# Projections, second normalisation's turn and first feed-forward product one head slot later in a two-layer block of sixteen heads

## The chip, the cores and the metric

The kernel runs on one NeuronCore of a Trainium2 chip. Its engines each have an instruction stream of their own and meet through semaphores: TensorE (PE, matmuls and transposes), VectorE (DVE), ScalarE (ACT), GpSimd (POOL) and SyncE (SP), which here only issues DMAs. The metric is the device time of one execution in microseconds (us), the median of several.

## What is computed

Two layers on x of 16 x 256 x 256, float32. The first is a conditioned mixture of eight experts with two experts chosen for each token. The second is an attention block with a feed-forward, and it is the part that the change touches:

```python
x = _ln(src) * (1.0 + scale) + shift
q = (x @ Wq + bq).reshape(B, S, N_HEAD, HEAD_DIM).transpose(0, 2, 1, 3)
k = (x @ Wk + bk)...            # 16 heads of 16
v = (x @ Wv + bv)...
scores = jnp.einsum('bhqd,bhkd->bhqk', q / math.sqrt(HEAD_DIM), k)
scores = scores + attention_bias
scores = jnp.where(src_mask, -jnp.inf, scores.astype(jnp.float32))
probs = jax.nn.softmax(scores, axis=-1).astype(v.dtype)
ctx = jnp.einsum('bhqk,bhkd->bhqd', probs, v)
x = x + (ctx @ Wo + bo)
h = _ln(x) * g2 + beta2
ff = _gelu2(h @ W1 + b1) @ W2 + b2
return x + ff
```

## The kernel before

The first 690 us or so route the tokens and run the experts in tiles of 128 tokens; the change leaves them alone. Then comes `transformer`, a pipeline over the 16 batch elements. Each engine has a function `step(n, par)` that is written out for n from -2 to 2 and from 13 to 17 and run in a hardware loop for the steps between, two steps (n odd, then n even) to a pass of the loop. Within a step `for h in range(H)` goes over sixteen slots, one for each head. There is no scheduler: the order of the calls in each engine's `step` is the order in which that engine issues them, and an engine that waits for a semaphore holds back all that is behind it.

A step n does three things at once:

- attention of element n. In slot h TensorE does `scores(h + 2)` (mask and scores into one of two banks `ps_s`, lines 1244 and 1246) and `turn_probs(h)` (transposes of the exponentials into one of two banks `ps_p`, line 1258). VectorE does `minimum(h + 1)` (line 1459: bias added, row minimum), ScalarE `exponentials(h + 1)` (line 1158) and the copy of the turned probabilities `take_probT(h)` (line 1164; four of the sixteen are VectorE's, line 1465). In slots 1, 5, 9 and 13 TensorE also weighs the values of four heads (`weigh`, line 1274).
- the projections of element n + 1: TensorE `turn_x`, `query_or_key` (line 1326), `values` (line 1334); ScalarE `modulate` (line 1171; it waits for `wo_done`, the output product of n - 1, whose residual lies in the same buffer) and `upper` (line 1178: the high part of query or key); VectorE `lower` (line 1489: the low part) and `take_values` (line 1497). SyncE sends both parts to memory (`send_parts`) and brings them back rearranged as stacks with 16 DMAs (`bring_stacks`); `scores` of element n + 1 begin in slot 14 and wait for the stacks.
- the second half of element n - 1: TensorE `output` (slot 4), `turn_h` (line 1344), `feed_up` (line 1359, four products) and `feed_down` (line 1369, slots 12 to 15; the first waits for all `take_up` and two `lower_gelu`, the second for all four `lower_gelu`). VectorE `residual`, `moments`, `normalise2` (line 1527), `split_hT` (lines 1533 and 1535), `take_up` (line 1542), `gelu` (line 1549), `prepare_sum` (line 1521); ScalarE `take_hT` (line 1190), `tanh` (line 1197), `upper_gelu` (line 1203); GpSimd `lower_gelu` (line 1117), and, for other elements, `gather`, `take_mask` (line 1124).

The key product and the values share a bank, `ps_g[0]`, with others; the values wait for `k_split`, that is for both halves of the key taken out of it, and `turn_h` waits in the same way for the query's in `ps_g[1]`. VectorE's combining of element n + 2 (`combine_first`, `combine_second`, `input_moments`, line 1425 on) has slots 12 to 14.

Of the kernel before, what the change touches and what calls it, by code (L numbers as in the profile page):

```python
# [82 lines left out]
def exists(n):  # L83

    return not isinstance(n, int) or 0 <= n < B
# [850 lines left out]
def transformer(nc, ctx, io, keep):  # L936
# [205 lines left out]
    def _(act):  # L1142
# [62 lines left out]
        def step(n, par):  # L1205
            for h in range(H):
                ahead, head = neighbour(n, h, 1)
                if exists(n - 1) and 8 <= h < 12:
                    tanh(n - 1, h - 8)
                if exists(ahead):  # L1210
                    exponentials(ahead, head, par if head else 1 - par)
                if exists(n) and by_scalar(h):
                    take_probT(n, h)
                if h == 2 and exists(n - 1):
                    take_ctx(n - 1, 1)
                if h == 10 and exists(n):
                    take_ctx(n, 0)
                if isinstance(n, int) and n == 0 and h == 8:
                    act.wait_ge(sem("setup_done"), 2)
                if exists(n + 1):  # L1220
                    if h == 3:
                        modulate(n + 1, 1 - par)
                    if h == 4:
                        upper(n + 1, "q", 1, q_b)
                    if h == 5:
                        upper(n + 1, "k", 0, vec[:, K_B:K_B + C])
                if exists(n - 1):
                    if h == 6:
                        take_hT(n - 1)
                    if 8 <= h < 12:  # L1230
                        upper_gelu(n - 1, h - 8)

        act.wait_ge(sem("setup_done"), 1)
        entries(act, step)
# [2 lines left out]
    def _(pe):  # L1237
# [136 lines left out]
        def step(n, par):  # L1374
            for h in range(H):
# [14 lines left out]
                if exists(n + 1):  # L1390
                    if h == 2:
                        turn_x(n + 1)
                    if h == 4:
                        query_or_key(n + 1, 1 - par, "q", wq, 1)
                    if h == 5:
                        query_or_key(n + 1, 1 - par, "k", wk, 0)
                if exists(n - 1) and h == 6:
                    turn_h(n - 1)
                if exists(n + 1) and h == 6:
                    values(n + 1, 1 - par)  # L1400
                if exists(n - 1):
                    if 7 <= h < 11:
                        feed_up(n - 1, h - 7)
                    if h >= 12:
                        feed_down(n - 1, h - 12)
                if h % GROUP == 1:
# [8 lines left out]
    def _(dve):  # L1415
# [165 lines left out]
        def step(n, par):  # L1581
# [3 lines left out]
            for h in range(H):  # L1585
# [7 lines left out]
                if exists(n - 1):  # L1593
# [6 lines left out]
                        moments(n - 1)  # L1600
                    if h == 5:
                        normalise2(n - 1)
                    if 8 <= h < 12:
                        gelu(n - 1, h - 8)
                    if 7 <= h < 11:
                        take_up(n - 1, h - 7)
                    if h == 7:
                        prepare_sum(n - 1)
                if exists(n + 1):
                    if h == 0 and not (isinstance(n, int) and n == -1):  # L1610
                        normalise(n + 1)
                    if h == 5:
                        lower(n + 1, "q", 1, q_b)
                    if h == 6:
                        if isinstance(n, int) and n == -1:
                            dve.wait_ge(sem("v_zeroed"), 2)
                        lower(n + 1, "k", 0, vec[:, K_B:K_B + C])
                if h == 6 and exists(n - 1):
                    split_hT(n - 1)
                if h == 6 and exists(n + 1):  # L1620
                    take_values(n + 1, 1 - par)
                if exists(n + 2):
                    if h == 12:
# [108 lines left out]
```

## Time and profile before

| | us |
|---|---|
| median of 3 runs | 1543.02 (1540.45 to 1543.23) |
| profiled execution | 1540.95, its span 1539.2 |
| TensorE matmuls busy | 1305.6, 85% of the span |
| TensorE weight loads | 1126.9, 73% |
| VectorE | 1207.3, 78% |
| ScalarE | 979.0, 64% |
| GpSimd | 722.3, 47% |
| mean granted TensorE clock | 0.967 |

The chain that ended last has TensorE with 29% of the span, ScalarE and VectorE with 8% each and 7% "issue". The steps 1 to 14 of the transformer take 46 to 55 us each. In the rows below, a row of the order of time gives the start, the duration, engine, line, operation, output and inputs, count, and in brackets the idle time ahead of it and what ended that; matmuls are pipelined, so the distance of two starts is what one costs the next, not its duration. Step 6 is the one from 1013.5 to 1060.3 us, and slot 4 of it begins with the turn at 1022.73.

### The profile page before, as it was taken

The numbers are of one execution on the slowest core, as the hardware profiler recorded it, in microseconds if no ns is written. First come the engines' busy times: TensorE is split into PE (matmuls) and PEld (weight loads), VectorE is DVE, ScalarE is ACT, GpSimd is POOL, SyncE is SP. The second block draws the span as 40 slices with busy tenths as digits, with TensorE's granted clock in tenths as the row PEclk, the third lists the DMA queues.
The fourth block names the chain that finished last, engine by engine and source line by source line (L and its number), as shares of the span: only waits on it lengthen the run. The fifth ranks groups of instructions, "written<-read, shape, count | busy, mean of one in ns | idle before, by whom it ended". The sixth has DMA issues, their size and how long they took to land.

```text
span 1539.2 us, 37068 instructions
## 1 busy us (share of the span) xinstructions
PE 1305.6 (85%) x9217; PEld 1126.9 (73%) x9217; DVE 1207.3 (78%) x3280; ACT 979.0 (64%) x2358; POOL 722.3 (47%) x629
## 2 busy tenths in 40 slices
PE   2666599999999999982799998898988889999985
PEld 2555488888888888872678777777776777878875
DVE  3887899999999999976577777676775776777763
ACT  2222488888888888850666666565664666666761
POOL 1677488888888888863122223221332132222111
PEclk9999999999999999995899999898999999999997
DMA  3675333333343343326765566454663565556510
GB/s 113 226 238 198 134 130 127 126 132 124 125 133 125 124 133 126 129 81 221 227 188 184 160 196 189 149 168 141 186 201 124 172 185 165 173 166 188 172 56 14
DMA packets 195251, 236.53 MB, mean 154 GB/s; under 512 B 20448, under 2 KB 176288, under 8 KB 195168
## 3 DMA queue, kind: packets, MB, share of 16 engines
q1 hardware_dynamic: 182512, 198.51, 41.4%
q10 hardware_dynamic: 6480, 20.32, 4.1%
q0 software_dynamic: 6176, 16.79, 3.2%
q8 instruction: 28, 0.46, 0.1%
q14 instruction: 55, 0.45, 0.1%
HBM read 195.84 MB, written 39.71 MB: 153 GB/s over the span
## 4 chain that ended last, share of the span: by engine, by line
PE 29%; ACT 8%; DVE 8%; issue 7%; POOL 1%; SPq 1%; DVEq 0%; ACTq 0%; DMA 0%; POOLq 0%
PE ps_p L1258 5%; PE ps_g L1369 5%; PE ps_g L1326 4%; ACT bias L1158 4%; PE ps_ctx L1274 3%; PE ps_s L1244 3%; DVE bias L1459 2%; PE ps_g L1359 2%; PE ps_g L1315 2%; PE ps_s L1246 2%; DVE up_f L1542 2%; PE ps_g L1296 1%; ACT act_hi L1203 1%; PE ps_g L1316 1%; POOL act_lo L1117 1%
## 5 line engine op out<-in xcount | busy, mean ns | idle before, releaser
L351 POOL TENSOR_TENSOR w_lo<-w,w_hi 128x512 fp32r<-128x512 f32 x284 | 422.6, 1518 | 100.4 <-ACT w_hi L412 100.4
L1158 ACT ACTIVATE bias<-bias,neg_max 128x256 f32<-128x256 f32 x512 | 255.6, 501 | 203.9 <-DVE neg_max L1459 202.3
L714 DVE TENSOR_TENSOR w_lo<-w,w_hi 128x512 fp32r<-128x512 f32 x284 | 302.1, 1102 | 1.0 <-ACT w_hi L406 1.0
L1459 DVE CUSTOM_DVE_ANT_0 bias<-ps_s,bias 128x256 f32<-128x256 f32 x512 | 193.2, 415 | 32.2 <-issue 20.9
L412 ACT ACTIVATE w_hi<-w 128x512 fp32r x284 | 179.3, 633 | 54.0 <-PE ps_y L507 35.9
L1099 POOL TENSOR_TENSOR rstd<-mv,minus_half 128x2 f32<-128x2 f32 x32 | 23.1, 723 | 391.2 <-DVE mv L1517 305.4
L1244 PE MATMUL ps_s<-mask_f,minus_ident 128*128 128x256 f32 x512 | 156.6, 327 | 48.2 <-DVE neg_max L1459 31.0
L406 ACT ACTIVATE w_hi<-w 128x512 fp32r x284 | 173.3, 633 | 21.5 <-DVE tile_tab L683 11.0
L1258 PE MATMUL ps_p<-const,bias 128*128 128x128 f32 x1024 | 163.1, 283 | 23.8 <-ACT bias L1158 22.1
L507 PE MATMUL ps_y<-w_hi,hidT_hi 128*128 128x256 f32 x568 | 168.9, 297 | 14.9 <-DVE hidT_lo L700 14.2
L1117 POOL TENSOR_TENSOR act_lo<-up_f,act_hi 128x512 fp32r<-128x512 f32 x64 | 84.3, 1318 | 188.3 <-ACT act_hi L1203 188.3
L1244 PEld LDWEIGHTS ps_s<-mask_f,minus_ident 128*128 128x128 f32 x512 | 100.3, 196 | 85.6 <-DVE neg_max L1459 44.5
L507 PE MATMUL ps_y<-w_hi,hidT_lo 128*128 128x256 f32 x568 | 161.6, 284 | 0.0
L507 PE MATMUL ps_y<-w_lo,hidT_hi 128*128 128x256 f32 x568 | 161.4, 284 | 0.0
L1258 PEld LDWEIGHTS ps_p<-const,bias 128*128 128x128 f32 x1024 | 118.0, 144 | 41.1 <-issue 19.3
L1246 PE MATMUL ps_s<-k_stack,q_stack 128*128 128x256 f32 x512 | 137.1, 289 | 0.0
L507 PEld LDWEIGHTS ps_y<-w_hi,hidT_hi 128*128 128x128 f32 x568 | 109.1, 192 | 32.0 <-DVE hidT_lo L700 23.8
L489 PE MATMUL ps_h<-w_hi,htokT_hi 128*128 128x512 f32 x284 | 118.2, 416 | 0.9 <-DVE htokT_lo L719 0.9
L1164 ACT ACTIVATE probT<-ps_p 128x512 f32<-128x512 f32 x192 | 111.4, 580 | 9.3 <-PE ps_p L1258 9.3
L489 PE MATMUL ps_h<-w_hi,htokT_lo 128*128 128x512 f32 x284 | 112.7, 397 | 0.0
L489 PE MATMUL ps_h<-w_lo,htokT_hi 128*128 128x512 f32 x284 | 111.9, 394 | 0.0
L507 PEld LDWEIGHTS ps_y<-w_lo,hidT_hi 128*128 128x128 f32 x568 | 109.5, 193 | 0.0
(244 smaller groups left out, 3380.0 us busy)
## 6 DMA issues: line engine op xcount, KB each, us to landing
bias<-bias_dram SPq DMA_DIRECT2D x128, 512.0 KB, 3.7
b_row<-b_dram SPq DMA_DIRECT2D x71, 512.0 KB, 3.5
w<-w_dram ACTq DMA_DIRECT2D x32, 512.0 KB
xin<-dispatch SPq DMA_DIRECT2D x71, 128.0 KB, 2.2
b_row<-b_dram SPq DMA_DIRECT2D x71, 128.0 KB, 3.1
expert_out<-xin SPq DMA_DIRECT2D x71, 128.0 KB, 1.7
q_stack<-q_hi_rows SPq DMA_DIRECT2D x64, 128.0 KB, 3.3
k_stack<-k_hi_rows SPq DMA_DIRECT2D x64, 128.0 KB, 3.4
```

Source lines behind the costliest of these rows:

```text
L351: pool.tensor_tensor(w2_part["lo"][:, k, :], w2_piece(e, k), w2_part["hi"][:, k, :].bitcast(F32), ALU.subtract).then_inc(sem("w2_split"), 1)
L406: act.activation(w1_part["hi"][:, k, :], w1_piece(e, k), ACT.Copy).then_inc(sem("w1_upper"), 1)
L412: act.activation(w2_part["hi"][:, k, :], w2_piece(e, k), ACT.Copy).then_inc(sem("w2_upper"), 1)
L489: last = pe.matmul(ps_h[i][:, :], htokT[a][:, c, :], w1_part[b][:, k, :], start=(c == 0 and n == 0), stop=(c == C - 1 and n == 2))
L507: last = pe.matmul(ps_y[:, 0:D], hidT[a][:, f * P:(f + 1) * P], w2_part[b][:, k, (f % 2) * D:(f % 2 + 1) * D], start=(f == 0 and n == 0), ...
L714: dve.tensor_tensor(w1_part["lo"][:, k, :], w1_piece(e, k), w1_part["hi"][:, k, :].bitcast(F32), ALU.subtract).then_inc(sem("w1_split"), 1)
L1158: act.activation(head_rows(h, j), head_rows(h, j), ACT.Exp, scale=-1.0, bias=neg_max[par][:, h, j:j + 1], accum_out=total[par][:, h, j:j + ...
L1164: act.activation(probT[:, h % (2 * GROUP), :, :], halves(ps_p[h % 2][:, :]), ACT.Copy).then_inc(sem("pT_scalar"), 1)
L1244: pe.matmul(ps_s[h % 2][:, j * T:(j + 1) * T], minus_ident[:], mask_f[par][:, j, :], start=True, stop=False)
L1246: last = pe.matmul(ps_s[h % 2][:, j * T:(j + 1) * T], q_stack[par][:, h, j * P:(j + 1) * P].bitcast(F32R), k_stack[par][:, h // 2, :].bitc ...
L1258: last = pe.transpose(ps_p[h % 2][:, kt * T + j * P:kt * T + (j + 1) * P], head_rows(h, j)[:, kt * P:(kt + 1) * P], ident)
L1459: dve.tensor_tensor_reduce(head_rows(h, j), ps_s[h % 2][:, j * T:(j + 1) * T], head_rows(h, j), -1.0, LARGEST, ALU.add, ALU.min, neg_max[p ...
```

## The change

Calls move from slot h to slot h + 1, on all engines together:

- TensorE: query product 4 to 5, key product 5 to 6, `turn_h` and `values` 6 to 7, the four `feed_up` from 7..10 to 8..11.
- ScalarE: `modulate` 3 to 4, `upper` of the query 4 to 5 and of the key 5 to 6, `take_hT` 6 to 7, the four `tanh` and `upper_gelu` from 8..11 to 9..12.
- VectorE: `lower` of the query 5 to 6 and of the key 6 to 7, `split_hT` and `take_values` 6 to 7, `take_up` from 7..10 to 8..11, `gelu` from 8..11 to 9..12. `prepare_sum` goes the other way, from slot 7 to slot 6.
- Unchanged: `output`, `residual`, `moments`, `normalise2`, `scale_ctx`, `weigh`, `feed_down`, `turn_x`, the combining of n + 2, and all of SyncE and GpSimd.

```diff
--- before.py
+++ after.py
@@ -1205,8 +1205,8 @@
         def step(n, par):
             for h in range(H):
                 ahead, head = neighbour(n, h, 1)
-                if exists(n - 1) and 8 <= h < 12:
-                    tanh(n - 1, h - 8)
+                if exists(n - 1) and 9 <= h < 13:
+                    tanh(n - 1, h - 9)
                 if exists(ahead):
                     exponentials(ahead, head, par if head else 1 - par)
                 if exists(n) and by_scalar(h):
@@ -1218,17 +1218,17 @@
                 if isinstance(n, int) and n == 0 and h == 8:
                     act.wait_ge(sem("setup_done"), 2)
                 if exists(n + 1):
-                    if h == 3:
+                    if h == 4:
                         modulate(n + 1, 1 - par)
-                    if h == 4:
+                    if h == 5:
                         upper(n + 1, "q", 1, q_b)
-                    if h == 5:
+                    if h == 6:
                         upper(n + 1, "k", 0, vec[:, K_B:K_B + C])
                 if exists(n - 1):
-                    if h == 6:
+                    if h == 7:
                         take_hT(n - 1)
-                    if 8 <= h < 12:
-                        upper_gelu(n - 1, h - 8)
+                    if 9 <= h < 13:
+                        upper_gelu(n - 1, h - 9)
 
         act.wait_ge(sem("setup_done"), 1)
         entries(act, step)
@@ -1390,17 +1390,17 @@
                 if exists(n + 1):
                     if h == 2:
                         turn_x(n + 1)
-                    if h == 4:
+                    if h == 5:
                         query_or_key(n + 1, 1 - par, "q", wq, 1)
-                    if h == 5:
+                    if h == 6:
                         query_or_key(n + 1, 1 - par, "k", wk, 0)
-                if exists(n - 1) and h == 6:
+                if exists(n - 1) and h == 7:
                     turn_h(n - 1)
-                if exists(n + 1) and h == 6:
+                if exists(n + 1) and h == 7:
                     values(n + 1, 1 - par)
                 if exists(n - 1):
-                    if 7 <= h < 11:
-                        feed_up(n - 1, h - 7)
+                    if 8 <= h < 12:
+                        feed_up(n - 1, h - 8)
                     if h >= 12:
                         feed_down(n - 1, h - 12)
                 if h % GROUP == 1:
@@ -1600,24 +1600,24 @@
                         moments(n - 1)
                     if h == 5:
                         normalise2(n - 1)
+                    if 9 <= h < 13:
+                        gelu(n - 1, h - 9)
                     if 8 <= h < 12:
-                        gelu(n - 1, h - 8)
-                    if 7 <= h < 11:
-                        take_up(n - 1, h - 7)
-                    if h == 7:
+                        take_up(n - 1, h - 8)
+                    if h == 6:
                         prepare_sum(n - 1)
                 if exists(n + 1):
                     if h == 0 and not (isinstance(n, int) and n == -1):
                         normalise(n + 1)
-                    if h == 5:
+                    if h == 6:
                         lower(n + 1, "q", 1, q_b)
-                    if h == 6:
+                    if h == 7:
                         if isinstance(n, int) and n == -1:
                             dve.wait_ge(sem("v_zeroed"), 2)
                         lower(n + 1, "k", 0, vec[:, K_B:K_B + C])
-                if h == 6 and exists(n - 1):
+                if h == 7 and exists(n - 1):
                     split_hT(n - 1)
-                if h == 6 and exists(n + 1):
+                if h == 7 and exists(n + 1):
                     take_values(n + 1, 1 - par)
                 if exists(n + 2):
                     if h == 12:
```

## Rows read from the trace of the kernel before

**Rows 1.** Window of step 6: span, each engine's busy time, clock, DMA share, GB/s.
```profile
1013.50:1060.30 46.80, 42.91 (x353) 36.99 (x352) 35.26 (x117) 31.40 (x94) 13.14 (x15) 1.00 0.58 181
```

**Rows 2.** Who waited for whom, 770 to 1500 us: total, times, longest.
```profile
PE ps_g L1326 <- ACT xmT L1171: 16.5, 14, 1.2
```

**Rows 3.** TensorE in order of time, step 6, slots 4 to 13.
```profile
1027.24 1.99 PE L1326 MATMUL ps_g<-xmT,wq 128*128 128x256 f32 x8 [1.17 <-ACT xmT L1171]
...
1029.54 0.60 PE L1258 MATMUL ps_p<-const,bias 128*128 128x128 f32 x4
1029.98 1.89 PE L1326 MATMUL ps_g<-xmT,wk 128*128 128x256 f32 x8
...
1033.38 0.60 PE L1258 MATMUL ps_p<-const,bias 128*128 128x128 f32 x4
...
1034.25 1.89 PE L1334 MATMUL ps_g<-wv,xmT 128*128 128x256 f32 x8
...
1036.45 0.60 PE L1258 MATMUL ps_p<-const,bias 128*128 128x128 f32 x4
...
1039.60 0.65 PE L1258 MATMUL ps_p<-const,bias 128*128 128x128 f32 x4 [0.39 <-ACT bias L1158]
...
1049.53 0.36 PE L1244 MATMUL ps_s<-mask_f,minus_ident 128*128 128x256 f32 x1 [0.84 <-DVE neg_max L1459]
...
1053.39 0.37 PE L1369 MATMUL ps_g<-ff_hi,act_hi 128*128 128x256 f32 x1
```

**Rows 4.** ScalarE in order of time, step 6, slots 4 to 6.
```profile
1029.35 0.84 ACT L1178 ACTIVATE q_hi<-ps_g,q_b 128x256 fp32r<-128x256 f32 x2 [0.70 <-PE ps_g L1326]
1030.07 0.51 ACT L1158 ACTIVATE bias<-bias,neg_max 128x256 f32<-128x256 f32 x1
...
1031.06 0.59 ACT L1164 ACTIVATE probT<-ps_p 128x512 f32<-128x512 f32 x1
1031.91 0.84 ACT L1178 ACTIVATE k_hi<-ps_g,vec 128x256 fp32r<-128x256 f32 x2 [0.26 <-PE ps_g L1326]
...
1034.02 0.60 ACT L1164 ACTIVATE probT<-ps_p 128x512 f32<-128x512 f32 x1 [0.30 <-PE ps_p L1258]
1034.51 1.01 ACT L1190 ACTIVATE h_rows<-ps_g,vec 128x256 f32<-128x256 f32 x2
```

**Rows 5.** VectorE in order of time, step 6.
```profile
1029.16 0.08 DVE L1459 DVE_READ_ACCUMULATOR2_ANT neg_max<- 128x1 f32 x1
...
1032.78 0.87 DVE L1489 SCALAR_TENSOR_TENSOR k_lo<-ps_g,vec,k_hi 128x256 fp32r<-128x256 f32 x2 [1.00 <-ACT k_hi L1178]
1035.56 0.43 DVE L1533 CAST hT_hi<-h_rows 128x512 fp32r<-128x512 f32 x1 [1.91 <-ACT h_rows L1190]
1036.02 0.98 DVE L1535 TENSOR_TENSOR hT_lo<-h_rows,hT_hi 128x512 fp32r<-128x512 f32 x1
...
1047.82 0.88 DVE L1542 TENSOR_SCALAR up_f<-ps_g,vec 128x256 f32<-128x256 f32 x2
```

**Rows 6.** GpSimd in order of time, step 6.
```profile
1035.68 1.66 POOL L1124 TENSOR_SCALAR mask_f<-mask 128x512 fp32r<-128x512 uint8 x1
...
1051.69 1.44 POOL L1117 TENSOR_TENSOR act_lo<-up_f,act_hi 128x512 fp32r<-128x512 f32 x1 [1.36 <-ACT act_hi L1203]
```

**Rows 7.** The same of step 9: TensorE, VectorE and GpSimd in order of time.
```profile
1182.78 2.00 PE L1326 MATMUL ps_g<-xmT,wq 128*128 128x256 f32 x8 [1.17 <-ACT xmT L1171]
...
1191.19 1.10 DVE L1533 CAST hT_hi<-h_rows 128x512 fp32r<-128x512 f32 x1 [1.99 <-ACT h_rows L1190]
...
1191.19 1.56 POOL L1124 TENSOR_SCALAR mask_f<-mask 128x512 fp32r<-128x512 uint8 x1
...
1209.51 0.37 PE L1369 MATMUL ps_g<-ff_hi,act_hi 128*128 128x256 f32 x1
```

**Rows 8.** Step 0 in order of time: VectorE, then TensorE in slot 14.
```profile
748.90 0.88 DVE L1489 SCALAR_TENSOR_TENSOR k_lo<-ps_g,vec,k_hi 128x256 fp32r<-128x256 f32 x2 [1.08 <-ACT k_hi L1178]
...
767.95 0.36 PE L1244 MATMUL ps_s<-mask_f,minus_ident 128*128 128x256 f32 x1 [4.18 <-issue]
```

## The prediction

> **What bounds the kernel now.** I read the windows of single steps first, then who waited for whom, then the instructions in order of time of TensorE, ScalarE, VectorE and GpSimd over one step. A step is one batch element: sixteen heads ("slots") of attention for element n, with the projections of n+1 and the output and feed-forward of n-1 dealt into the slots. The window of step 6 is 46.80 us long; TensorE has matmuls in flight for 42.91 of it and no other engine comes near that [rows 1]. So TensorE is the bound, at 92%, and a change of order can win at most its idle 3.9 us a step, or add to them. In step 6 these are: 1.17 us ahead of the query product, waiting for the modulated input (the same wait comes 14 times in the steps from 1 on [rows 2]), 0.39 at the turn of slot 8, 0.84 ahead of the scores issued in slot 12 [rows 3], and some shorter ones. In steps 5, 7, 9, 11 the loop body starts anew; they are longer at their beginning, which the change leaves alone. Step 6 has a granted clock of 1.00 in its whole window [rows 1], the upper of the two levels, 2.4 GHz, and I do the arithmetic there.
>
> What ties one step's end to its middle is the last feed-forward chain. The fourth `lower_gelu` on GpSimd starts at 1051.69 and lasts 1.44, to 1053.13 [rows 6], and `feed_down(1)`, which waits for it, starts at 1053.39 [rows 3]. From there to slot 1 of the next step TensorE runs without a gap of note. So the start of `feed_down(1)`, counted from the query product, is the figure to forecast: 1053.39 - 1027.24 = 26.15 us in step 6, and 1209.51 - 1182.78 = 26.73 us in step 9, a first pass through the loop body [rows 3, 7].
>
> **The change, part by part.** Nothing is added or taken away; all moves keep their engine. What comes out depends on three chains, worked out at step 6's own times.
>
> (a) *The query product.* It starts when ScalarE has modulated the input, which waits for the output product of n-1. The output product stays in slot 4, so the modulated input is ready as before and the query product still starts at 1027.24. New is that one scores-and-turn pair (about 1.0 us) runs in the hole ahead of it. Of the wait of 1.17 [rows 3] some 0.35 stays. That is what can be gained: 0.8 us a step, seen below as a pair done early.
>
> (b) *Key, values and the second normalisation's turn.* TensorE from the query product: from the key product to the turn of slot 6 are 3.40 us, with a weighing and a pair of scores (1029.98 to 1033.38) [rows 3]; the same content now follows the query product, so that turn comes at 1030.64, and the key product 0.44 later (1029.54 to 1029.98 [rows 3]), at 1031.08. Before, a weighing lay between the key product and the values; now none does. Query product, scores and the start of the turn took 2.30 (1027.24 to 1029.54), so after the key product the turn of slot 7 comes at 1033.38, and the values could start 0.87 later (1033.38 to 1034.25 [rows 3]), at 1034.25. But they wait for both halves of the key. ScalarE, from the minimum of head 6, which VectorE finishes at 1029.24 [rows 5]: exponentials 0.99 (1030.07 to 1031.06), probability copy 0.49 (1034.02 to 1034.51), `upper` of the query 0.72 (1029.35 to 1030.07) [rows 4], exponentials 0.99, copy 0.49, which ends about 1032.95. The key product is done 1.93 after its start (1029.98 to 1031.91 [rows 3, 4]), at 1033.01. `upper` 0.84 and `lower` 0.88 [rows 4, 5] end at 1034.75, against 1033.65 before. The values start at 1034.80 instead of 1034.25: a new stall of 0.55 us.
>
> Then ScalarE: `upper` 0.72, exponentials 0.99, copy 0.49, and `take_hT` from 1035.20, 1.01 long [rows 4], to 1036.21, one exponentials-and-copy later than before. VectorE's `split_hT` starts at 1036.25, when GpSimd's `take_mask` has been going since 1035.68 [rows 6]. What the mask does to it two rows bound. In step 6 the cast started ahead of the mask and took 0.43 [rows 5]; in step 9 both started at 1191.19 and the cast took 1.10 [rows 7], as if held for 0.67. Started 0.57 behind the mask it should be held for 0.1 only: 0.54 in all, then `hT_lo` 0.69 as at its undisturbed end (0.98 is the disturbed row [rows 5]), so `feed_up(0)` starts at 1037.57. The bounds are 0.43 and 1.10 for the cast. TensorE, from the values: 2.20 to the turn of slot 8 (1034.25 to 1036.45 [rows 3]), that is 1037.00, and 0.4 for it: a stall of some 0.15 us before `feed_up(0)`. Before, `hT_lo` ended at 1037.00 [rows 5] and the turn behind `feed_up(0)` came 2.60 later, at 1039.60 [rows 3]: it waited for VectorE's values, minimum, ScalarE's exponentials. The same run now ends in the turn of slot 9: 1037.52 + 2.60 = 1040.12.
>
> The Trainium skill, page "SBUF — State Buffer", section "Summary: rules for kernel authors", says that of VectorE in a two-port mode and GpSimd the second to issue is blocked wholly until the first is done. The row of step 9 disagrees for this pair: the mask ran to 1192.75 and the cast was over at 1192.29 [rows 7]. By the rule the cast would end 0.43 behind the mask's end, at 1037.77, `feed_up(0)` would start 0.98 later than my figure, and the thirteen steps that load a mask would add 13 us.
>
> (c) *First feed-forward product.* From the turn of slot 8 at 1039.60 to `take_up(3)` at 1047.82 [rows 3, 5] are 8.22 us, with three `feed_up`, two scores-and-turn pairs and one weighing; the content from the turn of slot 9 is the same, less a wait of 0.22 in slot 9: 7.98, so `take_up(3)` comes at 1048.10. Before, 5.31 us followed to the end of `lower_gelu(3)` (1047.82 to 1053.13 [rows 5, 6]). Now slot 12 stands behind it instead of slot 11, with the same instructions on ScalarE, but the third `upper_gelu` delays the fourth `tanh` by some 0.15: 5.45, and `feed_down(1)` starts at 1053.63. TensorE itself could start it 2.2 us earlier, so the holes of slots 11 and 12 (0.84 and its fellow) are not filled, they move behind `feed_down(0)`. `combine_first` shares slot 12 with `gelu(3)` now, but stands behind it; its 1.9 us delay only the minimum of head 14, wanted after `feed_down(1)`.
>
> Result: 1053.63 - 1027.24 = 26.39 us. Against 26.15 this is +0.24, against 26.73 it is -0.34, for five steps each (4, 6, 8, 10, 12 and 3, 5, 7, 9, 11): -0.5 in sum. Steps 1, 2, 13 and 14 are like step 6; I take +0.25 each: +1.0. Element 15 has no successor and loses cover for the later turn: +0.3. Steps together: +0.8.
>
> (d) *The stacks through memory.* The key's low part ends later, and SyncE sends both parts and brings them back as stacks behind it. In step 0 this is bare: TensorE stood 4.18 us until 767.95 for them, and the low key part had started at 748.90 and ended at 749.78 [rows 8], 18.17 us earlier. Step 0 has no output product, so nothing delays its modulation now; one slot later it waits for the minimum of head 5, and the query product starts about 1.95 later, the key product (with the weighing ahead of it) 3.04 later. All of it is exposed, once: +3.0 us. In steady steps 1034.75 + 18.17 = 1052.9, and the scores that need the stacks come behind `feed_down(1)` and a weighing, not before 1056: covered by some 3 us. The bias loads queued behind the stacks on SyncE move 1.1 us with them, into the same slack. Cover gone would cost up to the whole 1.1 us a step.
>
> Step -1 and the tail have nothing beside these steps: 0.
>
> Sum: 0.8 + 3.0 = +3.8 us. On the profiled run (1540.95 us, span 1539.2) that is 1544.8; on the median of the runs shown, 1543.02, it is 1546.8 us.
>
> **Rivals.** *Faster (A): the split is in time and TensorE's holes close.* TensorE's own work would put `feed_up(0)` at 1037.4 at the latest and, without the wait at the turn of slot 9, the last `feed_up` 1.2 us earlier than in my chain. `feed_down(1)` would be at 1052.4: -1.0 on steps like 6, -1.55 on those like 9, so 9 x -1.0 + 5 x -1.55 = -16.8, and with step 0's 3.0 about 1529 us. It decides if the minimum of head 9 gets done ahead of the split and the values; against it, VectorE's order puts it behind both. The Trainium skill, "Perfetto Trace Analysis", section "Optimization Strategy", says to find the gaps on the most-contended engine and make what they wait for come sooner; the gap of 1.17 [rows 2] is just such a one, and by that rule alone the change is this rival.
>
> *No change (B):* each step 0.1 to 0.3 better than my chain, which is its accuracy, and step 0 costs 3 us: 1543 to 1546, say 1545.
>
> *Clearly slower (C): the mask hits the cast in full.* The cast takes 1.10 and starts when the split starts, `feed_up(0)` and all behind come 0.56 later: +0.8 on nine steps, +0.2 on five, +8.2, and 3.3 for the ends: 1554.5. It decides if the mask's hold on VectorE lasts beyond 0.57 us. Held until the mask's end (1035.68 + 1.66 = 1037.34 [rows 6]), `feed_up(0)` would come 0.98 later and the time would be near 1560; that takes 0.03 of C's chance. It is the case of the page on SBUF.
>
> **How the numbers follow.** Forecast (+3.8) 0.40, C 0.15, B 0.28, A 0.10, and 0.07 that several of my waits come out shorter, about 1538. A measurement of this kernel can tell 0.2%, 3.1 us, from no change; the forecast and C lie above that: slower 0.55, same 0.28, faster 0.17. An error of 0.5 us a step is 7 us in fourteen. The range takes in C and half a step's error below: 1537 to 1557, leaving out A and the rule's case.
>
> **What would show it.** Right: no wait above 0.5 us ahead of the query product; a new wait of about 0.5 ahead of the values, for `k_lo`; a wait of about 2 us ahead of `feed_down(1)`, for GpSimd's `act_lo`; `feed_down(1)` 26.4 us behind the query product in steps of both kinds; the wait of step 0 near 7 us. Wrong: a wait for `k_lo` or `hT_lo` over 1 us (C or worse), no wait for `act_lo` (A), or TensorE waiting for the stacks in steady steps.

## The result and the profile after

The changed kernel takes 1561.24 us in the median of 4 runs (1553.97 to 1563.48) against 1542.28 us for the kernel before (1540.45 to 1543.23). The ratio is 1.012, with a 95% interval of 1.0097 to 1.0143: slower by some 19 us. The forecast was 1546.8, with a range of 1537 to 1557. The sign was right; the size and the range were not. Of the four runs three took 1560.65 to 1563.48 us at a mean granted clock of 0.956 to 0.958, and one 1553.97 us at 0.966; that one was not profiled.

The profiled run of the changed kernel took 1561.84 us, with a span of 1560.1 and a mean granted clock of 0.958 (before: 0.967). First its page: the busy times, and TensorE's granted clock in 40 slices.

```profile
PE 1322.3 (85%) x9217; PEld 1137.5 (73%) x9217; DVE 1185.5 (76%) x3280; ACT 978.8 (63%) x2358; POOL 726.5 (47%) x629
PEclk9999999999999999986999998998998999999998
```

TensorE is still the busiest engine, and in the steady steps no other comes near it. The steady steps run from slice 20 on. Up to the last slice their digits of the clock hold three 8s, where the kernel before has two; a slice is 39 us long, and what falls within a few microseconds of it hardly shows here. The mean of 0.958 says more: 0.9% less clock over the whole run.

Next, who waited for whom on TensorE from 770 to 1510 us (total, times, longest), to be set beside [rows 2]:

```profile
PE ps_g L1369 <- POOL act_lo L1117: 26.6, 14, 1.9
PE ps_s L1244 <- DVE neg_max L1459: 18.0, 13, 3.7
PE ps_p L1258 <- ACT bias L1158: 13.0, 35, 0.4
PE ps_g L1334 <- DVE k_lo L1489: 6.9, 14, 0.5
PE ps_g L1359 <- DVE hT_lo L1535: 3.9, 11, 1.9
PE ps_g L1326 <- ACT xmT L1171: 3.7, 14, 0.3
```

The wait of 1.2 us ahead of the query product has shrunk to 0.3. In its place stand 0.5 us for the key's low part and 1.9 us ahead of `feed_down(1)`, 14 times each, once in every steady step. The instructions of step 6 give the places. TensorE, as in [rows 3]:

```profile
1033.80 1.99 PE L1326 MATMUL ps_g<-xmT,wq 128*128 128x256 f32 x8 [0.26 <-ACT xmT L1171]
...
1041.47 1.99 PE L1334 MATMUL ps_g<-wv,xmT 128*128 128x256 f32 x8 [0.50 <-DVE k_lo L1489]
...
1044.60 0.39 PE L1359 MATMUL ps_g<-hT_hi,ff_hi 128*128 128x256 f32 x1 [0.23 <-DVE hT_lo L1535]
...
1060.71 0.36 PE L1369 MATMUL ps_g<-ff_hi,act_hi 128*128 128x256 f32 x1 [1.92 <-POOL act_lo L1117]
```

VectorE, as in [rows 5]; the addition into `x3b` is `prepare_sum`, which now lies in slot 6:

```profile
1037.06 0.69 DVE L1521 TENSOR_TENSOR x3b<-x,b 128x512 f32<-128x512 f32 x1
...
1040.54 0.88 DVE L1489 SCALAR_TENSOR_TENSOR k_lo<-ps_g,vec,k_hi 128x256 fp32r<-128x256 f32 x2 [0.80 <-ACT k_hi L1178]
1042.91 0.91 DVE L1533 CAST hT_hi<-h_rows 128x512 fp32r<-128x512 f32 x1 [1.49 <-ACT h_rows L1190]
1043.86 0.69 DVE L1535 TENSOR_TENSOR hT_lo<-h_rows,hT_hi 128x512 fp32r<-128x512 f32 x1
...
1055.16 0.88 DVE L1542 TENSOR_SCALAR up_f<-ps_g,vec 128x256 f32<-128x256 f32 x2
```

GpSimd, as in [rows 6], with the first of the gather's DMAs:

```profile
1037.17 1.60 POOL L1110 DMA_INDIRECT picked_rows<-expert_out,row_now  x1 [0.86 <-POOL row_now L1107]
...
1042.71 1.57 POOL L1124 TENSOR_SCALAR mask_f<-mask 128x512 fp32r<-128x512 uint8 x1
...
1059.30 1.27 POOL L1117 TENSOR_TENSOR act_lo<-up_f,act_hi 128x512 fp32r<-128x512 f32 x1 [1.35 <-ACT act_hi L1203]
```

The product `feed_down(1)` starts 1060.71 - 1033.80 = 26.91 us behind the query product; the forecast was 26.39. In the steps 3 to 12 it is 26.82 to 26.92, half a microsecond late in each. That is some 5 us in all and not 15. The rest is in steps like step 8. There TensorE stands for the same 1.9 us, and then something else happens:

```profile
1164.67 0.36 PE L1369 MATMUL ps_g<-ff_hi,act_hi 128*128 128x256 f32 x1 [1.91 <-POOL act_lo L1117]
1164.86 0.28 PE L1369 MATMUL ps_g<-ff_lo,act_hi 128*128 128x256 f32 x1
...
1165.15 0.41 PE L1369 MATMUL ps_g<-ff_hi,act_hi 128*128 128x256 f32 x1
...
1167.21 1.65 PE L1274 MATMUL ps_ctx<-probT,v_pad 128*32 128x256 f32 x16
...
1169.00 0.28 PE L1246 MATMUL ps_s<-k_stack,q_stack 128*128 128x256 f32 x1
```

From 1165.15 on the matmuls last 0.41 us instead of 0.28, the weighing 1.65 instead of about 1.07, until about 1169. The windows of the same stretch (us, busy time of TensorE, its weight loads, VectorE, ScalarE and GpSimd, granted clock, DMA share, GB/s):

```profile
1159.00:1164.00 5.00, 3.69 (x29) 3.13 (x27) 4.63 (x15) 4.12 (x12) 2.04 (x2) 1.00 0.80 253
1164.00:1169.00 5.00, 4.33 (x29) 3.16 (x30) 3.09 (x12) 2.15 (x8) 1.24 (x2) 0.66 0.50 166
1169.00:1174.00 5.00, 5.00 (x44) 5.00 (x44) 2.01 (x8) 1.69 (x5) 0.00 (x0) 1.00 0.05 14
```

The granted clock of the middle window is 0.66: most of it at the lower of the two levels, 1.2 GHz. In step 12 the same stand of 1.91 us has no such sequel; the clock stays at 1.00 and the matmuls at 0.28:

```profile
1374.79 0.36 PE L1369 MATMUL ps_g<-ff_hi,act_hi 128*128 128x256 f32 x1 [1.91 <-POOL act_lo L1117]
...
1375.60 0.28 PE L1369 MATMUL ps_g<-ff_hi,act_hi 128*128 128x256 f32 x1
```

Call such an idle stretch of TensorE a stand, and the fall of its clock to the lower level a drop. The drop comes behind the stand in 7 of the 14 steady steps (1, 4, 7, 8, 9, 10 and 14). The lengths of the steps, each taken from one start of slot 4 (its turn of the probabilities, 1022.73 in step 6 before) to the next, show its price:

```
step      1      2      3      4      5      6      7      8      9      10     11     12     13     14
before  46.44  46.98  47.35  53.96  47.58  53.92  47.99  53.64  47.33  53.92  47.34  46.53  46.44  46.05
after   48.12  47.14  47.42  56.09  48.10  54.41  49.58  56.22  49.61  56.20  48.05  47.28  46.62  47.99
```

(An interval counted to step n + 1's slot 4 holds the stand of step n.) Of a kind, with and without the drop: 48.12 against 46.62, 49.6 against 48.05, 56.1 against 54.41. A drop costs 1.5 to 1.8 us. Steps without one cost 0.1 to 0.75 us more than before, where the forecast had -0.34 to +0.25: steps 5 and 11, of the kind for which it had -0.34, came out at +0.5 and +0.7.

The whole difference of the two profiled spans, 20.9 us, is made up like this. Up to slot 4 of step 1 it is 2.0 us (step 0). Steps 1 to 14 add 17.4. What follows slot 4 of step 15 adds 1.5. Each step can be cut at two points, and the sums of the three pieces over steps 1 to 14, in us, show where the 17.4 lie:

| | slot 4 to the query product | query product to `feed_down(1)` | `feed_down(1)` to the next slot 4 |
|---|---|---|---|
| before | 63.9 | 368.8 | 252.7 |
| after | 65.8 | 374.0 | 263.1 |
| difference | +1.8 | +5.2 | +10.3 |

The last piece holds the drops: seven at about 1.5 us. In the steps without one it has the length of before or is up to 0.3 us shorter. The middle piece is what the forecast worked out. The first is longer in steps 5, 7, 9 and 11 (5.14 to 5.19 us for 4.50), where TensorE waits up to 0.44 us for VectorE's `ctxT` ahead of the output product; the kernel before has this wait in step 7 only, number 1 below in none, and what decides it stays open.

### The profile page after: what moved, and what is told of

It is laid out like the page before. It is cut to its first block, busy times and chain, and to the rows that moved or that the text cites. A ratio compares the mean times of both kernels' runs of the same rounds, so it can differ in the third digit from the quotient of the medians.

```text
span 1560.1 us, 37068 instructions
## 1 busy us (share of the span) xinstructions
PE 1322.3 (85%) x9217; PEld 1137.5 (73%) x9217; DVE 1185.5 (76%) x3280; ACT 978.8 (63%) x2358; POOL 726.5 (47%) x629
## 4 chain that ended last, share of the span: by engine, by line
PE 29%; ACT 9%; DVE 8%; issue 7%; POOL 2%; SPq 1%; DVEq 0%; DMA 0%; ACTq 0%; POOLq 0%
PE ps_p L1258 5%; PE ps_ctx L1274 4%; PE ps_g L1326 4%; PE ps_g L1369 4%; ACT bias L1158 4%; PE ps_g L1359 3%; PE ps_s L1244 2%; DVE bias L1459 2%; PE ps_g L1315 2%; PE ps_s L1246 2%; ACT probT L1164 1%; PE ps_g L1296 1%; POOL act_lo L1117 1%; DVE up_f L1549 1%; PE ps_g L1316 1%
```

## The experiments

All ratios are to the kernel before, run on the same chip, with a 95% interval. My theory was that two things add up: the order of the work costs a few microseconds more than forecast, and the stand ahead of `feed_down(1)` makes the clock fall, which costs the rest. The rivals were that the mask's hold on the cast is the cause, that one half of the change alone does the harm, and that the drop belongs to the new order rather than to the stand.

**1. Fill the stand.** The changed kernel, with 14 matmuls whose result is thrown away issued where TensorE stands:

```diff
         def feed_down(n, quarter):
             pe.wait_ge(sem("up_ready"), F * (n + 1))
+            if quarter == 1:
+                for i in range(14):
+                    pe.matmul(ps_g[1][:, 0:D], act_part["hi"][:, i % 4, 0:P], w2["hi"][:, i % 4, :], start=True, stop=True)
             pe.wait_ge(sem("act_split"), 4 * n + (4 if quarter else 2))
```

> The changed kernel, with 14 extra matmuls of TensorE (their product is thrown away) in slot 13, ahead of the second feed-down product, where TensorE stands 2 to 2.5 us for the last act_lo of GpSimd. They add 14 x 0.12 = 1.7 us of matmuls to each step and shorten no wait of any other engine. Theory 'clock': in seven steps the stand drops TensorE to its lower level, the next product then costs 2.6 us instead of 1.5; with the hole filled no step does so, the matmuls behind it stay at 0.28 us, and some 7 x 1.5 + 2 = 12 us go: about 1549 us. Rival 'order alone': the loss is the longer chain to act_lo, filler in the hole changes nothing: 1561 us (or more, where it overshoots). Rival 'stacks': slot 14 waits for the DMAs: 1561 us, slot 14 as late as before.

Measured: 1549.94 us (1548.70 to 1551.21), ratio 1.0048 (1.0031 to 1.0064), granted clock 0.969. TensorE in step 6:

```profile
1055.43 1.91 PE L1368 MATMUL ps_g<-ff_hi,act_hi 128*128 128x256 f32 x14
1057.53 0.39 PE L1372 MATMUL ps_g<-ff_hi,act_hi 128*128 128x256 f32 x1 [0.19 <-POOL act_lo L1117]
1057.76 0.28 PE L1372 MATMUL ps_g<-ff_lo,act_hi 128*128 128x256 f32 x1
```

`feed_down(1)` starts 26.82 us behind the query product for 26.91, TensorE has more work, and the kernel is 11.3 us faster. No steady step has the drop behind `feed_down(1)`. In the profiled execution steps 1 to 14 are 13.8 us shorter than in the changed kernel. By the pieces, 10.2 of them lie behind `feed_down(1)`, where the drops were, and that piece is back at its length of before (252.9); 2.7 lie ahead of the query product, where the wait for `ctxT` is absent, and 1.0 between. So of the 19 us some 10 are the clock's. The filled kernel is still 7.6 us slower than the kernel before: that is the figure that the forecast's own sum, 3.8, answers to.

**2. Take the mask out of the cast's way.** The changed kernel, with GpSimd making the mask ahead of the gather instead of behind it:

```diff
-            if exists(n + 2):
-                gather(n + 2)
             if exists(n + 1):
                 take_mask(n + 1, 1 - par)
+            if exists(n + 2):
+                gather(n + 2)
```

> The changed kernel, with GpSimd's take_mask ahead of its gather instead of behind. Theory: the mask no longer runs beside the cast of the second normalisation, the cast takes 0.43 instead of about 0.9, the first feed-up product starts 0.45 us earlier in the steps with a gather, and so does the second feed-down: 12 x 0.45 = 5 us less than 1561, about 1556, with the clock's part as it falls. Rival: the gather, now 1.6 us later, slows something else or the cast was slow for another reason: no change, 1561.

Measured: 1561.98 us (1558.86 to 1564.38), ratio 1.0122 (1.0092 to 1.0152), clock 0.958. The cast of all steps, first in the changed kernel, where the three numbers are the shortest, the median and the longest in ns:

```profile
L1533 DVE CAST hT_hi<-h_rows x15: 427/756/915, 796.1 to 1496.9; 128x512 fp32r<-128x512 f32 x15
```

and with the mask first:

```profile
L1533 DVE CAST hT_hi<-h_rows x15: 426/428/430, 799.6 to 1492.3; 128x512 fp32r<-128x512 f32 x15
```

The hold is gone, and `feed_down(1)` of step 8 starts 30.91 us behind the start of slot 4 instead of 31.38, as expected. Over steps 1 to 14 the piece from the query product to `feed_down(1)` is 4.6 us shorter in sum than in the changed kernel, 369.4 for 374.0. The wait ahead of it stayed at 1.9, 14 times (the whole chain moved, its end and TensorE's arrival together), and the clock fell in six steps, now 3, 5, 8, 10, 13 and 14: step 3 took 48.63 us, step 7 without a drop 47.08. Steps without one are 0.2 to 0.5 us shorter than in the changed kernel, and steps 1 to 14 of the profiled run 8.0 us in sum. But the query product of step 0 comes 2.9 us later (747.89 for 745.01), 1.6 of which lie ahead of the transformer (its first gather starts at 693.97 for 692.32), and from step 15's `feed_down(1)` to the end it is 50.4 us instead of 45.1. There the clock is lower too. A window near the end, first of the changed kernel, then of this one:

```profile
1520.00:1530.00 10.00, 6.95 (x60) 5.29 (x58) 3.83 (x9) 0.38 (x1) 0.00 (x0) 1.00 0.09 28
```

```profile
1520.00:1530.00 10.00, 7.25 (x44) 5.93 (x42) 2.07 (x4) 0.38 (x1) 0.00 (x0) 0.66 0.09 28
```

So in the profiled execution the gain in the steady steps was given back at both ends; why the clock of this stretch fell in this kernel and not in the other stays open. The stand and its drops are there without the hold, and the mask is not the cause of the 19 us. The holds themselves sum to 4.5 us in the changed kernel (each cast less 0.43) and to 4.7 in the kernel before.

**3. The feed-forward half alone.** The kernel before, with the second normalisation's turn, its split, the first feed-forward product and its activations one slot later, `prepare_sum` one earlier, and the projections where they were (two of the moves are shown):

```diff
-                if exists(n - 1) and h == 6:
+                if exists(n - 1) and h == 7:
                     turn_h(n - 1)
...
-                    if 7 <= h < 11:
-                        feed_up(n - 1, h - 7)
+                    if 8 <= h < 12:
+                        feed_up(n - 1, h - 8)
```

> The kernel before, with only the second normalisation's turn and the first feed-forward product one slot later on all engines (and prepare_sum one earlier); query, key and values stay. Theory: the values have no wait for the key, the 1.17 wait ahead of the query product stays. The last feed-up product comes one scores-and-turn pair later than before, less what the hole in slots 11 and 12 gave; the wait for the last act_lo is 2 us and drops the clock: 1555 to 1565 us. Rival 'projections do it': near 1543.

Measured: 1619.72 us (1614.71 to 1627.28), ratio 1.0488 (1.0452 to 1.0525), clock 0.936; far above what was expected. TensorE's waits:

```profile
PE ps_g L1359 <- DVE hT_lo L1535: 24.7, 13, 1.9
...
PE ps_g L1369 <- POOL act_lo L1117: 24.5, 13, 1.9
```

The turn now stands behind the values on TensorE, and the cast waits for ScalarE, which takes the turned rows behind the exponentials of head 8. `feed_up(0)` of step 6 starts 18.2 us behind the start of slot 4; in the changed kernel it is 15.3. There are two stands of 1.9 us in a step, and a drop can follow each. What I had left out when I wrote the expectation is that in the changed kernel the turn goes *ahead* of the values; alone it goes behind them.

**4. The projections' half alone.** The kernel before, with the modulation, query, key and values one slot later (on VectorE the key's low part and the values are put ahead of `take_up(0)` in slot 7, since TensorE issues `feed_up(0)` behind the values there; TensorE's moves are shown):

```diff
                 if exists(n + 1):
-                    if h == 4:
+                    if h == 5:
                         query_or_key(n + 1, 1 - par, "q", wq, 1)
-                    if h == 5:
+                    if h == 6:
                         query_or_key(n + 1, 1 - par, "k", wk, 0)
...
-                if exists(n + 1) and h == 6:
+                if exists(n + 1) and h == 7:
                     values(n + 1, 1 - par)
```

> The kernel before, with only modulation, query, key and values one slot later on all engines; turn_h and the feed-up products stay (on VectorE lower of the key and take_values of slot 7 stand ahead of take_up). Theory: the wait ahead of the query product shrinks to 0.35 and a wait for the key's low part appears ahead of the values; slots 11 and 12 keep their hole, the act_lo chain starts no later than before, so no long wait at the second feed-down and no drop of the clock: 1540 to 1550 us, 2 of it from step 0. Rival 'projections do it': 1555 or more.

Measured: 1602.78 us (1600.38 to 1605.52), ratio 1.0388 (1.0358 to 1.0418), clock 0.951. Missed as well. TensorE's longest wait in total:

```profile
PE ps_g L1334 <- DVE k_lo L1489: 51.3, 14, 4.0
```

and VectorE ahead of it, in order of time:

```profile
1058.29 0.43 DVE L1533 CAST hT_hi<-h_rows 128x512 fp32r<-128x512 f32 x1 [2.40 <-ACT h_rows L1190]
1058.75 0.98 DVE L1535 TENSOR_TENSOR hT_lo<-h_rows,hT_hi 128x512 fp32r<-128x512 f32 x1
...
1060.34 0.86 DVE L1489 SCALAR_TENSOR_TENSOR k_lo<-ps_g,vec,k_hi 128x256 fp32r<-128x256 f32 x2
```

The split of slot 6, which itself waits 2.40 us, stands ahead of the key's low part on VectorE, so that the values stand 4 us for it. There is no wait for `act_lo` here. But the clock was expected to hold, and it doesn't: behind the wait of 4.00 us in step 9 the product of the values lasts 3.78 us, where it is 1.99 in the changed kernel. The two halves need one another: either alone puts a waiting instruction in front of one that TensorE wants sooner. So the cost of the change can't be split between them, and neither run says which of its moves costs the 19 us. (That the order on the engines is what makes these two so slow is read from the waits; no run put back a single call.)

**5. Put work in the stand.** The changed kernel, with the weighing of slot 13 ahead of `feed_down(1)` instead of behind it:

```diff
-                    if h >= 12:
+                    if h >= 12 and h != 13:
                         feed_down(n - 1, h - 12)
                 if h % GROUP == 1:
                     before, head = neighbour(n, h, -GROUP - 1)
                     if exists(before):
                         weigh(before, head // GROUP, par if head < H - GROUP else 1 - par)
+                if exists(n - 1) and h == 13:
+                    feed_down(n - 1, 1)
```

> The changed kernel, with slot 13's weighing of values (1.07 us of TensorE, its inputs long ready) ahead of the second feed-down product instead of behind. Theory 'clock and chain': TensorE's stand ahead of that product shrinks from 1.9 to about 0.9 us, too short to drop the clock; every step is 1.0 us shorter on top, since the weighing no longer follows. From the filler's 1549.9: 14 x 1.0 = 14 less, 1536 us, 0.4% faster than the kernel before. Rival 'order alone, no clock part': 1561 - 14 = 1547. Rival 'a stand of 0.9 drops it too': 1547 as well, with feed-down matmuls of 0.41 us in some steps.

Measured: 1529.67 us (1529.03 to 1533.40), ratio 0.9916 (0.9901 to 0.9931), clock 0.968. Waits, then TensorE in step 6:

```profile
PE ps_g L1369 <- POOL act_lo L1117: 13.5, 15, 0.9
```

```profile
1048.47 1.07 PE L1274 MATMUL ps_ctx<-probT,v_pad 128*32 128x256 f32 x16
...
1050.46 0.36 PE L1369 MATMUL ps_g<-ff_hi,act_hi 128*128 128x256 f32 x1 [0.92 <-POOL act_lo L1117]
```

The stand is halved by 1.07 us of work that had to be done anyway, and none of the 15 stands is followed by the lower clock. One call moved in one engine's order turns a kernel 1.2% slower than before into one 0.8% faster, below both kernels. It is even better than expected (1536). `feed_down(1)` itself comes no earlier: from the query product to it the sum is 374.0 us, as in the changed kernel. Steps 1 to 14 are 15.8 us shorter in sum than with the filler, 1.1 each, which is the weighing; the rest, 2.3 us of the two profiled spans, lies at the ends and was not followed up.

**6. Both.** Number 5 with number 2's edit on top:

> The same, and GpSimd's take_mask ahead of its gather. In the changed kernel the second feed-down started 0.4 to 0.5 us earlier by that, 30.9 instead of 31.4 us behind slot 4, yet the median did not fall, because the clock dropped as often. With no stand that drops the clock it should show: 12 x 0.45 = 5 us less than with the weighing first alone, about 1531 us. Rival: mask first gains nothing: 1536.

Measured: 1529.62 us (1528.67 to 1530.95), ratio 0.9913 (0.9901 to 0.9926). The profiled spans are 1526.9 and 1528.8, the medians the same. In the profiled executions steps 1 to 14 are 3.8 us shorter than in number 5, which the medians don't show. The mask's place is worth less here than these medians can tell, and the 5 us expected did not come in them.

**7. The mask first in the kernel before.** Number 2's edit, made in the kernel before:

> The kernel before, with GpSimd's take_mask ahead of its gather. Theory: the cast and hT_lo run undisturbed in all steps, as in step 14 before, where the second feed-down started 30.3 us behind slot 4 against 30.7 and 31.2: 0.35 us less in 8 steps, 0.9 less in 5: about 7 us, 1535 us. Rival: that wait is covered by another: 1542.

Measured: 1539.25 us (1535.89 to 1541.91, 9 runs), ratio 0.9979 (0.9967 to 0.9991). The cast, in the kernel before and here:

```profile
L1533 DVE CAST hT_hi<-h_rows x15: 426/875/1107, 793.3 to 1476.0; 128x512 fp32r<-128x512 f32 x15
```

```profile
L1533 DVE CAST hT_hi<-h_rows x16: 426/428/452, 794.5 to 1508.1; 128x512 fp32r<-128x512 f32 x16
```

The kernel before had the hold too, in more than half of its steps: [rows 5] and [rows 7] were its two ends. Taking it away is worth 3.3 us, less than the 7 expected. In the profiled execution, the fastest of the nine, steps 1 to 14 are 6.5 us shorter, near the 7. With a hold of the same size in both kernels, it can't be what makes the changed one slower.

**8. The stand alone, in the old order.** The kernel before, with two further subtractions on GpSimd, into spare buffers, ahead of the fourth `lower_gelu`:

```diff
+            for i in range(2 if pair == 3 else 0):
+                pool.tensor_tensor(spare[i][:], up_f[:, at:at + 2, :],
+                                   act_part["hi"][:, 2 * pair:2 * pair + 2, :].bitcast(F32), ALU.subtract)
             pool.tensor_tensor(act_part["lo"][:, 2 * pair:2 * pair + 2, :], up_f[:, at:at + 2, :],
```

> The kernel before, with two extra operations of GpSimd (1.28 us each, into spare buffers) ahead of the fourth act_lo of each step: TensorE stands about 2.2 us ahead of the second feed-down product, as in the changed kernel, and nothing is moved. It costs 15 x 2.3 = 34 us by itself: 1576 us. Theory 'clock': on top the clock drops in some of the steps, visible as 0.41 us matmuls of that product, 1.5 us each: 1580 to 1590. Rival 'the drop needs the new order': 1576, all these matmuls at 0.28.

Measured: 1599.27 us (1595.24 to 1601.05), ratio 1.0354 (1.0336 to 1.0372), clock 0.956. TensorE in one step with a drop, and the windows of the same stretch:

```profile
1076.41 0.36 PE L1373 MATMUL ps_g<-ff_hi,act_hi 128*128 128x256 f32 x1 [2.26 <-POOL act_lo L1121]
...
1077.44 0.28 PE L1373 MATMUL ps_g<-ff_hi,act_lo 128*128 128x256 f32 x1
...
1077.71 0.41 PE L1373 MATMUL ps_g<-ff_lo,act_hi 128*128 128x256 f32 x1
...
1078.27 1.94 PE L1278 MATMUL ps_ctx<-probT,v_pad 128*32 128x256 f32 x16
```

```profile
1070.00:1075.00 5.00, 3.71 (x28) 3.30 (x28) 5.00 (x12) 4.00 (x12) 3.65 (x3) 1.00 0.84 236
1075.00:1080.00 5.00, 3.59 (x28) 2.26 (x28) 3.71 (x12) 1.82 (x8) 1.98 (x3) 0.76 0.31 105
```

The drop comes in the old order as well, once TensorE stands there. From one `feed_down(1)` to the next, steps of one kind take either 49.26 us (from step 5's to step 6's) or 50.76 (from step 3's to step 4's); without the edit it is 46.76. That is 2.5 us for the later chain and, behind 8 of the 14 stands, 1.5 for the clock. The rival that the drop belongs to the new order is out. The time came out above even the expectation of the clock theory. In sum the order's 2.5 a step would give about 1577, and eight drops 12 more. The rest lies at the ends of the profiled execution: the first gather starts 3.6 us later than before, slot 4 of step 1 another 1.8, and what follows slot 4 of step 15 takes 9.3 us longer, 5.0 of them in step 15, which has a stand and a drop too. Why the start is late stays open.

**9. The weighing first in the kernel before.** Number 5's edit, made there:

> The kernel before, with slot 13's weighing ahead of the second feed-down product. Theory 'the gain of weighing first is the hole that the change made': in the order before, TensorE has no hole there, the same instructions only change places, and the time stays: 1542 us, second feed-down 1.0 us later behind slot 4 (31.7), slot 14 at the same place. Rival 'weighing first is good in any order' (it gave 0.8% against the kernel before on top of the change): about 1530.

Measured: 1544.17 us (1539.36 to 1550.66, 12 runs), ratio 1.0004 (0.9991 to 1.0017): no change. Before, TensorE had no stand ahead of `feed_down(1)` [rows 3], so nothing was filled. The 12.9 us that number 5 gains over the kernel before, run on the same chip (1542.54), belong to the change and this edit together.

## Why the prediction missed

**(a) The query product** was right. The wait came out at 0.26 for 0.35 forecast.

**(b) Key, values and the turn** was right in place and somewhat short in size. The stall ahead of the values is 0.50 for 0.55. The cast was put at 0.54 and took 0.91 in step 6 and 0.75 in step 9. The forecast had it start 0.57 behind the mask's start. In the changed kernel the mask itself is later: GpSimd's first gather DMA takes 1.60 us (1.14 before) now that VectorE's `prepare_sum` was moved beside it, and the cast of step 6 starts only 0.20 behind the mask. That it then ends 1.11 behind the mask's start, as it does in [rows 7] with 1.10, was the forecast's own rule, only fed with a wrong start. What I left out is that `prepare_sum` moves too, and onto what. The cost is 0.47 of the 0.52 us by which `feed_down(1)` missed its 26.39: `feed_up(0)` starts 10.80 us behind the query product for 10.33 forecast, 0.37 of it by the cast's length and 0.10 by its start. (The recorded sum has a slip besides: 1048.10 and 5.45 make 1053.55 and not 1053.63. The 0.08 between them can stand for the way from GpSimd's end to the product's start, which is 0.14 in step 6.)

The Trainium skill, page "SBUF — State Buffer", section "Summary: rules for kernel authors", has the second of the two engines to issue blocked wholly until the first is done. The mask of step 6 ran to 1044.28 and the cast behind it was over at 1043.82, so the trace again disagrees for this pair, as the forecast said, and this rule's case near 1560 is not why the time came out near it. The gather's 1.60 goes with the addition beside it: in the changed kernel it is 1.58 to 1.65 in all 13 steps in which the two overlap. In number 2, with the same additions but the gather behind the mask and clear of them, it is 1.14, as before.

**(c) The first feed-forward product** is the step that failed. It said that "the holes of slots 11 and 12 (0.84 and its fellow) are not filled, they move behind `feed_down(0)`", with TensorE able to start `feed_down(1)` 2.2 us earlier. They did: the wait is 1.9 us in each of 14 steps, for `act_lo`, just as named. But I priced the moved idle time at its length, and so at nothing, since it was only moved. In the kernel before it lay in pieces, 0.84 and less [rows 3]. In one piece of 1.9 us it is followed, in 7 of 14 steps, by some microseconds at TensorE's lower level, and these cost 1.5 to 1.8 us each. Number 1 gives the price of that without touching the order: some 10 of its 11.3 us. Number 8 makes it come in the old order; number 5 takes it away by halving the stand. The trace of the kernel before had both sides of it already. Its waits of 1.17 us ahead of the query product are followed by no drop in any of 14 steps. Behind a longer one, where the loop body starts anew, the matmuls last 0.41 us:

```profile
964.28 0.55 PE L1244 MATMUL ps_s<-mask_f,minus_ident 128*128 128x256 f32 x1 [3.71 <-DVE neg_max L1459]
964.64 0.41 PE L1246 MATMUL ps_s<-k_stack,q_stack 128*128 128x256 f32 x1
```

These bounds, 1.17 and 3.71, left a stand of 1.9 us open, and the prediction gave it neither a term nor a rival.

**(d) The stacks** were right in the steady steps: TensorE doesn't wait for them there. For step 0 the forecast was +3.0, of which 2.0 came. VectorE starts the key's low part 2.85 us later, as reckoned, but from there to the scores of slot 14 it takes 17.55 us for 19.05 before. These start at 769.30 for 767.95:

```profile
751.75 0.88 DVE L1489 SCALAR_TENSOR_TENSOR k_lo<-ps_g,vec,k_hi 128x256 fp32r<-128x256 f32 x2 [2.26 <-ACT k_hi L1178]
```

```profile
769.30 0.55 PE L1244 MATMUL ps_s<-mask_f,minus_ident 128*128 128x256 f32 x1 [4.16 <-issue]
```

The forecast had this wait grow to 7; it stayed at 4.16 (4.18 in [rows 8]), so TensorE reaches it later as well.

**In sum.** The forecast was +3.8. The order's part measured +7.6 (number 1). The steps were to give 0.8 of the 3.8; by the pieces of the changed kernel it is 5.2 from the query product to `feed_down(1)`, which is ten steps at half a microsecond over the forecast, and 1.8 ahead of the query product, which had no term. With the 2.0 up to slot 4 of step 1 and the 1.5 of the end, where the forecast had 3.0 for step 0, that comes to 10.5 in the profiled execution of the changed kernel and 7.7 in number 1's. The clock's part, +10.3, had no term. Of the rivals, the faster one (A) needed the split in time, and it isn't. It rested on the Trainium skill's page "Perfetto Trace Analysis", section "Optimization Strategy": find the gaps on the most-contended engine and make what they wait for come sooner. Here the gap ahead of the query product was closed, from 1.17 to 0.26, and a longer one opened behind. No change (B) is out by the 19 us. The slower one (C), with the mask hitting the cast, had 1554.5 by a hold longer than the forecast's 0.54; it was 0.91 in part of the steps, and taking the hold away altogether changed the median by nothing here (number 2) and by 3.3 us in the kernel before (number 7). The observed time lies past it for another reason than C gives.

## What to carry to other kernels

When a change gathers small gaps of TensorE into one longer gap, don't price it at its length: look in the trace for stands shorter and longer than it, read the duration of the matmuls behind them, and where it lies between, keep a term for a lower clock. Before undoing such a change, look for work that is ready and can be put into the new gap: here one weighing moved ahead of the waiting product made the difference between 1561 and 1530 us, where the same move in the kernel before, without the gap, gave nothing. And when steps are moved past one another, list also the small ones that move along (here an addition of 0.69 us) and what each now runs beside.

## What the hardware showed that was not expected

- A stand of 1.9 us in a step of 47 is followed by a lower granted clock in 7 of 14 steps of the changed kernel, stands of 1.90 to 2.27 us in 8 of 14 steps of number 8, stands of 0.86 to 0.93 us in none of 15 in number 5, and those of 1.17 us in none of 14 in the kernel before. Between steps of the same content I can't tell what picks the ones that drop; that stays open.
- Making TensorE do 14 useless matmuls, 1.91 us a step, made the kernel 11.3 us faster, some 10 of them by the clock.
- The mask's making on GpSimd (1.57 us) holds VectorE's cast until 1.11 us behind the mask's start, whether the cast started together with it, 0.20 or 0.36 behind, and not until the mask's end.
- The gather's first DMA on GpSimd took 1.58 to 1.65 us beside VectorE's addition of two tiles in SBUF (13 steps of the changed kernel), and 1.14 clear of it (number 2).
